# A graph-attention layer: product of mask and a maximum of two factors in place of sorted step sums

### What does this kernel compute?

```python
x_proj = einsum('bnd,hdf->bhnf', x, W)                 # 8 heads of 16
e = leaky_relu(e_src[..., :, None] + e_dst[..., None, :], 0.2)
e = e + (softplus(beta_tilde) * log(adj + 1e-6))[:, None, :, :]
e = where(adj > 0, e, finfo.min)
attn = softmax(e, axis=-1)
h = einsum('bhij,bhjf->bhif', attn, x_proj)
return h.transpose(0, 2, 1, 3).reshape(B, N, D) @ W_out.T
```

### What was edited?

For each head, one f32 row of factors over the queries, exp(GTOP - SHIFT - relu(...)), is capped and kept on the partitions of `gamp`; partition p holds head p mod 8. A column factor for each key lies in `ew[:, 1]`. The map is mask times the maximum of the two, in f32, and the values are multiplied by exp of the key's term, with 16 more columns that hold that factor itself, for the denominator. 42 of a batch's 64 maps are made by VectorE from a copy of the head's row that TensorE spreads over the partitions into PSUM. The other 22 are made by ScalarE (two passes) and GpSimd (product with the mask) from a copy of the row that DMA transfers make in SBUF. The maps are streamed through TensorE in f32, with the values as the stationary operand; the sums of a head come out transposed, ScalarE copies them, TensorE turns them and adds the partial sums, and VectorE divides. The splits, the sums of split terms and the mixing on GpSimd are gone. A few waits count in finer steps and are otherwise as before.

```diff
-POOL_SPLIT = 5
-ACT_TILES = 6
+FAR = QTOP + SHIFT
+GPS_GROUPS = [1, 2, 1, 2, 1, 2, 2, 0]
+VEC_GROUPS = [NT // 2 - g for g in GPS_GROUPS]
...
+        vf1 = arena[:, 1, 0:NT * H1 * 32].rearrange("p (t h f) -> p t h f", h=H1, f=32)
+        gam = arena[:, 0, :].rearrange("p (s n) -> p s n", n=N)
+        made1 = maps[:, 0:4, :]
+        cut1 = maps[:, 4:8, :]
...
 # sync engine
+                sp.wait_ge(gam8_ready.sem, gam8_ready.at(b, 1))
+                for h in range(H1 - 1):
+                    if h >= 4:
+                        sp.wait_ge(over1.sem, over1.at(b, 2 * GPS_BEFORE[h - 3]))
+                    gam_in[h % 4].by(sp.dma_start(gam[:, h % 4, :], gamp[h:P:H1, :].unsqueeze(1).broadcast_to([P // H1, H1, N])), 16)
...
 # GpSimd
-                split_low(H1, F1, r1, v1[:, :, :, :], 0, POOL_SPLIT)
...
                 for h in range(H1):
-                    link(gp.tensor_tensor(tb, gsum[:, :, h, :], tb, ALU.subtract))
-                    link(gp.tensor_tensor(ta, ta, wA, ALU.mult))
-                    link(gp.tensor_tensor(tb, tb, wB, ALU.mult))
-                    link(gp.tensor_tensor(ta, ta, lone[:, :, h * F1:(h + 1) * F1], ALU.add))
-                    mixed.by(gp.tensor_tensor(ta, ta, tb, ALU.add))
+                    for g in range(GPS_GROUPS[h]):
+                        n = GPS_BEFORE[h] + g
+                        for odd in range(2):
+                            t = cut1[:, 2 * (n % 2) + odd, :]
+                            gp.wait_ge(lifted1.sem, lifted1.at(b, 2 * n + odd + 1))
+                            cut1_ready.by(gp.tensor_tensor(t, t, mask_t[:, 2 * (VEC_GROUPS[h] + g) + odd, :],
+                                                           ALU.mult))
...
 # ScalarE
+                capped1.by(act.activation(gamp[:, :].rearrange("p (a n) -> p a n", a=2), ps[:, 4:6, :], ACT.Relu,
+                                          bias=bias1[:, 0:1], scale=SLOPE - 1.0))
+                gam8_ready.by(act.activation(gamp[:, :], gamp[:, :], ACT.Exp, bias=bias3[:, 1:2], scale=-1.0))
...
+                for h in range(H1):
+                    if GPS_GROUPS[h]:
+                        act.wait_ge(gam_in[h % 4].sem, gam_in[h % 4].at(b, 16 * (h // 4 + 1)))
+                    for g in range(GPS_GROUPS[h]):
+                        n = GPS_BEFORE[h] + g
+                        jt = 2 * (VEC_GROUPS[h] + g)
+                        if n >= 2:
+                            act.wait_ge(pv1.sem, pv1.at(b, 5 * GPS_AT[n - 2] + 5))
+                        for odd in range(2):
+                            over1.by(act.activation(cut1[:, 2 * (n % 2) + odd, :], gam[:, h % 4, :], ACT.Relu,
+                                                    bias=ew[:, 0, jt + odd, h:h + 1]))
+                        for odd in range(2):
+                            t = cut1[:, 2 * (n % 2) + odd, :]
+                            act.wait_ge(over1.sem, over1.at(b, 2 * n + odd + 1))
+                            lifted1.by(act.activation(t, t, ACT.Identity, bias=ew[:, 1, jt + odd, h:h + 1]))
+                    if h >= 2:
+                        out1(h - 2)          # copies ps[:, 4 + h % 2] to ctx1
...
 # VectorE
-                split_high(H1, F1, r1, v1[:, :, :, :], 0)
-                split_rest(H1, F1, r1, v1[:, :, :, :])
...
+                factors1()
...
                 for h in range(H1):
-                    steps(h, h, sbc[:, h % 2, :])
-                    if h == 0:
-                        g_sums()
-                    else:
-                        t_sums(h - 1)
+                    ve.wait_ge(gam_ps.sem, gam_ps.at(b, h + 1))
+                    for g in range(VEC_GROUPS[h]):
+                        n = VEC_BEFORE[h] + g
+                        if n >= 2:
+                            ve.wait_ge(pv1.sem, pv1.at(b, 5 * VEC_AT[n - 2] + 5))
+                        for odd in range(2):
+                            jt = 2 * g + odd
+                            made1_ready.by(ve.scalar_tensor_tensor(
+                                made1[:, 2 * (n % 2) + odd, :],
+                                ps[:, 2 * (h % 2):2 * (h % 2) + 2, :].rearrange("p a n -> p (a n)"),
+                                ew[:, 1, jt, h:h + 1], mask_t[:, jt, :], ALU.max, ALU.mult))
+                    if h and h % 2 == 0 and h >= 4:
+                        scaled1(h // 2 - 2)  # adds, divides, writes bufc for two heads
+                scaled1(H1 // 2 - 2)
+                scaled1(H1 // 2 - 1)
...
 # TensorE
+                def spread1(h):
+                    if h >= 2:
+                        pe.wait_ge(made1_ready.sem, made1_ready.at(b, 2 * VEC_BEFORE[h - 1]))
+                    for half in range(2):
+                        ins = pe.matmul(ps[:, 2 * (h % 2) + half, :], ident[:, h:h + 1].broadcast_to([P, P]),
+                                        gamp[:, half * HALF:(half + 1) * HALF], start=True, stop=True)
+                    gam_ps.by(ins)
...
+                def values1(h, g):
+                    if g < VEC_GROUPS[h]:
+                        m, src = VEC_BEFORE[h] + g, lambda m, odd: made1[:, 2 * (m % 2) + odd, :]
+                        pe.wait_ge(made1_ready.sem, made1_ready.at(b, 2 * m + 2))
+                    else:
+                        m, src = GPS_BEFORE[h] + g - VEC_GROUPS[h], lambda m, odd: cut1[:, 2 * (m % 2) + odd, :]
+                        pe.wait_ge(cut1_ready.sem, cut1_ready.at(b, 2 * m + 2))
+                    if g == 0 and h >= 2:
+                        pe.wait_ge(ctx1_out.sem, ctx1_out.at(b, h - 1))
+                    for odd in range(2):
+                        for half in range(2):
+                            c = 64 * odd + 32 * half
+                            ins = pe.matmul(ps[c:c + 32, 4 + h % 2, :], vf1[:, 2 * g + odd, h, :],
+                                            src(m, odd)[:, half * HALF:(half + 1) * HALF],
+                                            start=(g == 0), stop=(g == NT // 2 - 1))
+                    pv1.by(ins, 5)
...
+                for h in range(H1):
+                    for g in range(NT // 2):
+                        values1(h, g)
+                        if g == VEC_GROUPS[h] - 1 and h + 2 < H1:
+                            spread1(h + 2)
+                        if h >= 2 and g == 1:
+                            turn1(h - 2)     # 4 matmuls against fold into ps[:, 6 + h // 2 % 2]
```

More of the change, by code:

```diff
@@ L42 @@
 AHEAD = [3, 3, 3, 3, 2, 2, 0, 0]
-POOL_SPLIT = 5
 SHIFT, GTOP, QTOP = 40.0, 75.0, 110.0
-ACT_TILES = 6
+FAR = QTOP + SHIFT
+GPS_GROUPS = [1, 2, 1, 2, 1, 2, 2, 0]
+VEC_GROUPS = [NT // 2 - g for g in GPS_GROUPS]
+GPS_BEFORE = [sum(GPS_GROUPS[:h]) for h in range(H1 + 1)]
+VEC_BEFORE = [sum(VEC_GROUPS[:h]) for h in range(H1 + 1)]
+VEC_AT = [h * NT // 2 + g for h in range(H1) for g in range(VEC_GROUPS[h])]
+GPS_AT = [h * NT // 2 + VEC_GROUPS[h] + g for h in range(H1) for g in range(GPS_GROUPS[h])]
 class Signal:
@@ L118, in program @@
         v2 = sb("v2", [P, NT, H1, 32])
-        v1 = sb("v1", [P, NT, H1, DH1 + 1])
+        v1 = sb("v1", [P, NT, D])
         v3 = sb("v3", [P, NT, 1, D + 1])
         gsum = sb("gsum", [P, NT, H1, DH1 + 1])
-        csum = sb("csum", [P, H1 * (DH1 + 1)])
+        csumc = sb("csumc", [P, 1])
+        meanw = sb("meanw", [1, D])
+        gamp = sb("gamp", [P, N])
+        wrow = sb("wrow", [P, 2, P])
+        csum3 = sb("csum3", [1, D + 1])
         stats = sb("stats", [P, NT, 6])
@@ L144, in program @@
         bias3 = sb("bias3", [P, 2])
+        cols = sb("cols", [P, 3])
+        fold = sb("fold", [P, 64])
+        bias1 = sb("bias1", [P, 1])
         ones_k = sb("ones_k", [P, 2], BF16)
@@ L213, in program @@
         lin_out = signal("lin_out", 2)
[L214 to L215 removed]
+        top1 = signal("top1", 1)
+        top1T = signal("top1T", 1)
         top_diag = signal("top_diag", 2)
@@ L218, in program @@
         args_ready = signal("args_ready", 2)
[L219 to L224, removed]
+        weights = signal("weights", 3)
+        rows_ps = signal("rows_ps", 3)
+        bias1_ready = signal("bias1_ready", 1)
+        capped1 = signal("capped1", 1)
+        gam8_ready = signal("gam8_ready", 1)
+        gam_ps = signal("gam_ps", H1)
+        gam_in = [signal(f"gam_in{s}", 32 - 16 * (s == 3)) for s in range(4)]
+        csumc_ready = signal("csumc_ready", 1)
+        meanw_ps = signal("meanw_ps", 1)
+        minus_q = signal("minus_q", 1)
+        vf1_ready = signal("vf1_ready", 1)
+        made1_ready = signal("made1_ready", 2 * VEC_BEFORE[H1])
+        over1 = signal("over1", 2 * GPS_BEFORE[H1])
+        lifted1 = signal("lifted1", 2 * GPS_BEFORE[H1])
+        cut1_ready = signal("cut1_ready", 2 * GPS_BEFORE[H1])
+        pv1 = signal("pv1", 5 * NT * H1 // 2)
+        ctx1_out = signal("ctx1_out", H1)
+        turned1 = signal("turned1", H1)
+        step3_ready = signal("step3_ready", NT)
         capped3 = signal("capped3", 1)
@@ L380, in inv_root @@
```

(190 more changed lines are left out.)

162 lines of the change are left out of this document (26 added, 136 removed).

### What does the profiler show before the change?

One profiled execution on the slowest core, in us unless ns is written; L12 is line 12 of the kernel. 1 busy time (PEld: TensorE's weight loads), 2 busy tenths in 40 slices (PEclk: granted clock), 3 DMA queues, 4 the chain that ended last, 5 costly groups with the idle time before them and its releaser, 6 DMA issues.

```text
span 3673.0 us, 53340 instructions
## 1 busy us (share of the span) xinstructions
PE 2617.7 (71%) x16837; PEld 1237.1 (34%) x16837; DVE 2477.6 (67%) x6980; ACT 1651.3 (45%) x1861; POOL 764.8 (21%) x626
## 2 busy tenths in 40 slices
PE   3667865788657877569775597756967569676696
PEld 1242342423424224242243333333333333324334
DVE  4785567865677656776567765776657766677664
ACT  1453534635346444354443554444544436345352
POOL 1430014300243002330123301332013320133100
PEclk9887978889878898788887798977989779898798
DMA  2001000010000100001000010000000000000100
GB/s 70 7 1 35 1 7 7 1 36 1 7 7 1 35 1 7 6 5 31 1 7 6 10 27 1 7 7 14 22 1 7 6 19 17 1 7 1 25 11 6
DMA packets 47317, 43.19 MB, mean 12 GB/s; under 512 B 14576, under 2 KB 33648, under 8 KB 47024
## 3 DMA queue, kind: packets, MB, share of 16 engines
q1 hardware_dynamic: 47024, 39.57, 4.4%
HBM read 10.03 MB, written 4.19 MB: 4 GB/s over the span
## 4 chain that ended last, share of the span: by engine, by line
issue 55%; PE 17%; DVE 13%; POOL 11%; ACT 3%; POOLq 0%; DVEq 0%; ACTq 0%
PE ps L1430 4%; DVE maps L896 2%; PE ps L1203 2%; PE ps L1175 2%; PE ps L1156 2%; POOL bufd L410 2%; POOL rstd L380 2%; PE ps L1165 1%; ACT parts L523 1%; PE ps L1267 1%; DVE maps L860 1%; DVE maps L1069 1%; POOL arena L435 1%; POOL arena L432 1%; POOL arena L436 1%
## 5 line engine op out<-in xcount | busy, mean ns | idle before, releaser
L991 DVE CUSTOM_DVE_ANT_0 junk<-ps,block_n 128x512 bf16<-128x512 f32 x1024 | 664.9, 685 | 373.1 <-issue 368.0
L569 ACT ACTIVATE maps<-ps 128x1024 f32<-128x1024 f32 x512 | 522.8, 1024 | 428.8 <-PE ps L1338 426.9
L523 ACT ACTIVATE parts<-maps,sd 128x1024 bf16<-128x1024 f32 x384 | 412.2, 1138 | 210.8 <-DVE maps L860 204.8
L1317 PE MATMUL ps<-arena 96*128 96x512 bf16 x1024 | 426.5, 420 | 107.1 <-DMA arena<-ones_b 80.2
L380 POOL TENSOR_TENSOR rstd<-mv,neg_half 128x4 f32<-128x4 f32 x96 | 95.8, 1012 | 1635.7 <-DVE mv L736 1635.7
L1336 PE MATMUL ps<-arena 97*128 97x512 bf16 x1024 | 400.2, 391 | 19.1 <-ACT arena L559 18.2
L1338 PE MATMUL ps<-block_t,neg_ident_b 128*128 128x512 bf16 x1024 | 398.7, 389 | 0.0
L896 DVE SCALAR_TENSOR_TENSOR maps<-ps,limit_t 128x1024 f32<-128x1024 f32 x256 | 301.4, 1219 | 75.8 <-PE ps L1203 63.7
L536 ACT ACTIVATE maps<-maps 128x1024 f32<-128x1024 f32 x256 | 270.8, 1058 | 166.8 <-DVE maps L896 161.6
L1282 PE MATMUL ps<-arena,maps 128*128 128x102 bf16 x4096 | 251.7, 215 | 112.6 <-DVE maps L863 62.8
L860 DVE TENSOR_TENSOR maps<-parts,block_t 128x1024 bf16<-128x1024 bf16 x384 | 305.2, 852 | 15.7 <-ACT parts L523 8.8
(11 more groups left out here) (221 smaller groups left out, 3981.5 us busy)
## 6 DMA issues: line engine op xcount, KB each, us to landing
arena<-parts SPq DMA_DIRECT2D x768, 32.0 KB, 2.0
maps<-in_adj SPq DMA_DIRECT2D x1, 4096.0 KB, 12.7
xin<-in_x SPq DMA_DIRECT2D x8, 512.0 KB, 4.0
out_x<-xr SPq DMA_DIRECT2D x8, 512.0 KB, 3.6
wqkv<-in_L_gnn_w_qkv SPq DMA_DIRECT2D x1, 192.0 KB, 5.0
ffn<-in_L_gnn_w SPq DMA_DIRECT2D x2, 64.0 KB, 3.6
bufd<-in_L_gnn_a SPq DMA_DIRECT2D x1, 128.0 KB, 3.6
brow<-in_L_gnn_ln_g SPq DMA_DIRECT2D x2, 64.0 KB, 5.4
```

What stands on the lines that cost most here:

```text
L523: sign_ready.by(act.activation(sign[:, k % 4, :], src, ACT.Sign, bias=sd[:, jt, nh + h:nh + h + 1]))
L569: p2_ready.by(act.activation(maps[:, n % 4, :].rearrange("p (a n) -> p a n", a=2), ps[:, 2 * (n % 2):2 * (n % 2) + 2, :], ACT.Exp))
L991: nat_used.by(ve.tensor_tensor_reduce(junk[:, n % 3, :], ps[:, 6 + n % 2, :], block_n[:, it, half * HALF:(half + 1) * HALF], 1.0, -3.0e38, ...
L1317: nat_ps.by(pe.matmul(ps[:, 6 + n % 2, :], stq[0:K2, h, it * P:(it + 1) * P], stk[0:K2, h, half * HALF:(half + 1) * HALF], start=True, sto ...
```

### How long did it take before?

| group (page) | count | mean ns |
|---|---|---|
| L523 ACT, sign of a row, 128x1024 | 384 | 1138 |
| L860 DVE, map from the sign, bf16 | 384 | 852 |
| L863 DVE, map made alone, bf16 | 128 | 1274 |
| L1282 PE, map by split values, bf16 | 4096 | 215 |
| L1267 PE, mask by split values, bf16 | 512 | 376 |
| L536 ACT, exp of a map, f32 | 256 | 1058 |
| engine busy, share of the span | PE 71%, DVE 67%, ACT 45%, POOL 21% | |

### Did it help?

Run time went up by 0.76%.

The kernel got slower. Its time is 3710.6 us (median of 7 runs, 3708.3 to 3712.5) against 3674.7 us; the ratio is 1.0076, with a 95% interval of 1.005 to 1.0101. The forecast was 3540 us.

A forecast was written before the change was run, and what follows sets the result against it. Four engines near 55 to 60 us each bound the second layer's loop: 66 to 72 us plus 3.5 behind, ending near 1154 instead of 1171.8 us. Gain about 17 us a batch, 136 in eight: 3540 us, range 3475 to 3625.

The forecast's parts named there:

- the splits of the values and the mixing: Second layer, before and behind the head loop: both on the path; without the splits the loop starts 12 us earlier, about 1081.5 us.
- The costs of single operations: Second layer's loop: VectorE map 1.219 us, GpSimd product about 2.4, ScalarE pass 1.06, TensorE group in f32 about 1.07.
- The strongest way to a slower time: Second layer: maps from PSUM take 2.047 us, VectorE needs 91 us, kernel about 3705 us; slower overall given 0.06.
- the one from four engines of 55 to 60 us each to a loop of 66 to 72 us: Second layer's head loop: four engines near 55 to 60 us each give 66 to 72 us, plus 3.5 us behind it.
- the two groups of buffers: Second layer's loop: only two groups of buffer between engines, groups taken in order; included in the 66 to 72 us estimate.

### Why was the prediction wrong?

The main cause of the slower time is a ring of waits between ScalarE's queue and TensorE's. In the new second layer ScalarE makes its share of head h's maps and only then copies the sums of head h-2 out of PSUM. Its passes wait for TensorE to free their buffers, mostly in head h-1, and TensorE may not start head h before the copy. So ScalarE's work for a head (4.3 us for one group of maps, 8.4 us for two) falls, wholly or in part, into time in which TensorE, and soon VectorE, stand still. In one batch TensorE waited 22.5 us for the copy and ScalarE 33.8 us for TensorE, and VectorE stood 39.5 us waiting for TensorE. With nothing changed but the copy, put ahead of the passes, the kernel took 3544.1 us in place of 3710.6 us, and was 3.7% faster than the kernel before instead of 0.8% slower. The work that was taken away is gone from the path as forecast: in the third batch the loop starts 12 us earlier. It then ends 6.5 us later than the old one did, since it takes 96.4 us with its tail.

Point by point:

- That the splits of the values and the mixing fall away from the path was right. The loop of the third batch was expected to start at 1081.5 us on the clock of the trace of before, and it started at 1081.9 us.
- The costs of single operations were about right. VectorE's map took 1.276 us against 1.219 us assumed, GpSimd's product 2.13 against 2.4 us, ScalarE's pass 1.14 against 1.06 us, and a group on TensorE 1.06 us at full clock, against 1.07 us. The transfers of the rows cost one wait of 1.2 us in the batch.
- The strongest way to a slower time was said to be maps at 2.047 us each, for a kernel of about 3705 us. The measured time is near that, but by chance: the maps took 1.276 us. And the 2.047 us was no price of the operation. It was a mean of ten instructions in a stretch, four slow ones and six fast ones; over the whole trace the same operation of the fourth layer had a median of 1.272 us and a longest of 3.368 us. A mean of few instructions should be looked up with its median before a rival is priced by it. What made the four slow is shown below.
- The step that failed is the one from four engines of 55 to 60 us each to a loop of 66 to 72 us, with 3.5 us behind it. It named the two groups of buffers, but not the place of the copy in ScalarE's queue. The order was in the diff: the copy of head h-2 after the passes of head h, the passes behind a wait for the group two back, and the first group of head h behind the copy. Laid out for one head, these three lines give the ring. The loop took 96.4 us with its tail, where 69.5 to 75.5 us were forecast.
- That four engines could share the work in about that time was right, once the order lets them. With the copy first the loop, tail included, took 76.1 us, with a third pair of buffers and the copy left where it was 71.3 us, and with both 64.4 us, for kernel times of 3544.1, 3497.9 and 3463.9 us. Each edit cuts the ring at another place, and their gains (166.5 and 212.7 us) do not add: both together give 246.7 us.
- The sharing as ordered was worse than none. With all 64 maps on VectorE, and neither ScalarE, GpSimd nor the transfers helping, the kernel took 3625.6 us, 85 us less than with 22 maps given away.
- Contention of GpSimd with VectorE was no part of the loss. In the new loop both ran for long at the same time, and the products took 2.12 to 2.15 us each, the maps 1.26 to 1.29 us. The Trainium skill, "GPSIMD Engine Reference", section "Specifications", says that the two engines contend when VectorE's instruction has two SBUF inputs or runs in a two-port mode; here one of its inputs is in PSUM, and the trace agrees with that. The fourth layer of the kernel before shows what two SBUF inputs do, and where the 2.047 us came from. There the same operation reads both its row and the mask from SBUF. The second batch, and then the same maps of the last batch, which has no GpSimd work beside them:

```profile
946.01 6.35 DVE L1069 SCALAR_TENSOR_TENSOR maps<-bufd,ew,mask_t 128x1024 f32<-128x1024 f32 x2 [0.24 <-ACT bufd L594]
947.95 3.33 POOL L397 TENSOR_TENSOR xin<-xin,brow 128x1024 f32<-128x1024 f32 x1
...
953.42 7.25 DVE L1069 SCALAR_TENSOR_TENSOR maps<-bufd,ew,mask_t 128x1024 f32<-128x1024 f32 x6
```

```profile
3645.97 9.66 DVE L1069 SCALAR_TENSOR_TENSOR maps<-bufd,ew,mask_t 128x1024 f32<-128x1024 f32 x8 [0.23 <-ACT bufd L594]
```

Beside two sums on GpSimd, the first from 945.43 to 947.99 us, the two maps took 3.06 and 3.37 us; the next six, with GpSimd idle, took 7.25 us together, and all eight of the last batch 9.66 us. GpSimd's two sums took 2.56 and 3.33 us, where the shortest of the kind takes 2.34 us. The first seven batches all show this. So the operation costs about 1.27 us by itself and more than 3 us beside GpSimd when both inputs are in SBUF. The new maps, with the row in PSUM, stay at 1.276 us beside GpSimd; no run gave the new loop its row in SBUF.

The Trainium skill, "PSUM — Partial Sum Buffer", section "Engine vs sequencer instructions", calls the queues of ScalarE, VectorE and GpSimd strict first-in first-out. The trace agrees: in the third batch the sums of head 4 were complete at 1151.35 us, but their copy started at 1171.93 us, after the passes issued before it.

Part of what the ring costs is TensorE's clock, which fell behind its waits. The windows of the kernel after around the change from head 5 to head 6 in the third batch (busy us of TensorE first, granted clock third from the end):

```profile
1162.00:1165.00 3.00, 2.40 (x21) 0.82 (x20) 1.98 (x5) 1.39 (x2) 0.00 (x0) 1.00 0.00 0
1165.00:1172.00 7.00, 0.00 (x0) 0.00 (x0) 0.00 (x0) 7.00 (x8) 5.09 (x3) 0.84 0.00 0
1172.00:1176.00 4.00, 3.36 (x16) 0.68 (x16) 1.37 (x2) 0.98 (x3) 3.29 (x2) 0.50 0.00 0
```

Before the wait the clock is at its upper level of 2.4 GHz and 16 matmuls take 1.92 us. For 7 us TensorE does nothing, and in the stretch behind it the clock is 0.50, the lower level of 1.2 GHz, and 16 matmuls of the same form take 3.64 us. Over the loop the granted clock is 0.82 in the kernel after and 0.95 with the copy ahead of the passes and a third pair of buffers, and TensorE is busy for 69.5 and 56.1 us with the same work. Against the kernel before the clock makes little difference: in the same passage of the layer (1077 to 1172 us) it was 0.83.

What stays open is how the 246.7 us divide between the waits themselves and the lower clock behind them; no run held the clock fixed. Nor did a run change the order of the groups in a head, GpSimd's last, or give VectorE's maps a third pair of buffers; with both edits VectorE still waits 7.6 us for TensorE in the third batch.

### What carries over to other kernels?

When work is shared among engines, write down for one turn of the loop each engine's queue in order, with the wait ahead of every item, and look for a ring: an item that another engine needs standing behind an item that waits for that engine. Busy times that sum to less than the loop say nothing about it, and the profile shows it as two engines that each name the other as what ended their idle time. Put the short copy that frees an accumulator ahead of the long work that waits for buffers, or give that work one buffer more; then compare with the version without any sharing.

### What did the runs show that was not expected?

- Two tiles more on GpSimd's side (a third pair) were worth 213 us of 3711, more than moving the copy (166.5 us).
- The maps in f32 from PSUM, with a pointer to a column factor and a bf16 mask, have durations of 1.276 us, but follow each other every 1.19 us: six of them span 7.24 us in the timeline of the kernel after, and (7.24 - 1.276) / 5 is 1.19.
- Transfers that read 16 partitions of `gamp` and write 128 partitions of 4 KB each (512 KB) took a median of 6.5 us from issue to landing (4.2 to 9.2 us), and with seven of them a batch ScalarE waited for one only, for 1.2 us in the third batch.
